# Six repeated matmuls into the free projection bank in score steps without a group

**Profile.** How to read it: one execution, slowest core, us unless ns; L and a number is a source line. 1 busy time by engine, 2 the same in 40 slices (tenths; PEclk the granted TensorE clock), 3 DMA queues, 4 the chain that set the end, 5 groups by cost and what they waited for, 6 DMA issues and landing times.

```text
span 1576.4 us, 24998 instructions; the slowest of 8 cores (1568.7 to 1576.4 us)
## 1 busy us (share of the span) xinstructions
PE 1257.8 (80%) x5952; PEld 418.4 (27%) x5952; DVE 1388.1 (88%) x2338; ACT 1329.1 (84%) x1515; POOL 752.5 (48%) x840
## 2 busy tenths in 40 slices
PE   3676679869896998669898799759885899789848
PEld 2221223223231332213232233213221232223214
DVE  5699999899899899899999799889988899889974
ACT  5689989889789899889889799879988899889842
POOL 3211102695038652495135942396137851397472
PEclk9877989979898999869999999859996899989969
DMA  8999377687854344513752237412643144233632
GB/s 241 188 177 163 75 137 175 121 140 131 247 109 133 107 155 147 121 34 108 225 123 81 77 128 189 110 33 96 226 108 80 54 160 152 70 102 107 207 115 79
DMA packets 156112, 206.17 MB, mean 131 GB/s; under 512 B 123139, under 2 KB 123139, under 8 KB 143110
## 3 DMA queue, kind: packets, MB, share of 16 engines
q1 hardware_dynamic: 154438, 185.71, 41.0%
q0 software_dynamic: 1536, 18.88, 10.1%
HBM read 170.99 MB, written 37.76 MB: 132 GB/s over the span
## 4 chain that ended last, share of the span: by engine, by line
issue 31%; PE 29%; DVE 20%; POOL 11%; ACT 5%; DMA 3%; DVEq 1%; SPq 0%; POOLq 0%; ACTq 0%
PE pacc L652 21%; DVE srow L676 7%; PE sg L584 7%; DVE srow L672 6%; POOL x_r L1028 3%; ACT srow L795 2%; DVE st L694 2%; DMA wbuf<-wscr 2%; DVE st L695 2%; PE pacc L643 1%; POOL xrT L971 1%; POOL optT L1035 1%; POOL xkT L983 1%; POOL rs_t L936 1%; ACT tmp L859 1%
## 5 line engine op out<-in xcount | busy, mean ns | idle before, releaser
L795 ACT ACTIVATE srow<-srow,nm 128x2048 f32<-128x2048 f32 x404 | 808.5, 2004 | 79.4 <-DVE srow L676 78.9
L676 DVE TENSOR_SCALAR_CACHE_REDUCE srow<-sg,nm 128x1024 f32<-128x1024 f32 x404 | 506.9, 1281 | 40.7 <-PE sg L584 37.7
L584 PE MATMUL sg<-kb,qb 64*128 64x512 bf16 x2048 | 345.0, 417 | 228.6 <-DVE srow L676 97.1
L672 DVE TENSOR_SCALAR_CACHE_REDUCE srow<-sg 128x1024 f32<-128x1024 f32 x404 | 483.8, 1221 | 29.2 <-PE sg L584 22.5
L795 ACT ACTIVATE x_ln<-x_ln,nm 128x2048 f32<-128x2048 f32 x108 | 216.9, 2008 | 53.6 <-DVE x_ln L676 53.6
L652 PE MATMUL pacc<-wbuf,optT 128*128 128x512 bf16 x928 | 229.3, 392 | 1.7
L652 PE MATMUL pacc<-hT,wbuf 128*128 128x512 bf16 x768 | 199.3, 406 | 8.4 <-DMA wbuf<-wscr 3.3
L1021 POOL TENSOR_TENSOR opb<-tmp,alpha 128x512 bf16<-128x512 f32 x56 | 58.1, 1042 | 285.7 <-DVE alpha L760 219.0
L584 PEld LDWEIGHTS sg<-kb,qb 64*128 64x128 bf16 x2048 | 64.5, 96 | 480.1 <-issue 480.1
L676 DVE TENSOR_SCALAR_CACHE_REDUCE x_ln<-sg,nm 128x1024 f32<-128x1024 f32 x108 | 138.6, 1283 | 29.2 <-PE sg L584 26.6
L652 PE MATMUL pacc<-xkT,wbuf 128*128 128x512 bf16 x544 | 140.7, 405 | 22.2 <-ACT tmp L868 16.0
(11 more groups left out here) (92 smaller groups left out, 1373.5 us busy)
## 6 DMA issues: line engine op xcount, KB each, us to landing
wbuf<-wscr SPq DMA_DIRECT2D x91, 1024.0 KB, 6.2
x_r<-x_in SPq DMA_DIRECT2D x50, 512.0 KB, 8.6
out_tm<-x_r SPq DMA_DIRECT2D x64, 256.0 KB, 2.7
wscr<-wpk POOLq DMA_DIRECT2D x14, 1024.0 KB, 12.7
hscr<-kb SPq DMA_DIRECT2D x24, 256.0 KB, 8.7
x_ln<-x_in SPq DMA_DIRECT2D x8, 512.0 KB, 11.9
srow<-x_in SPq DMA_DIRECT2D x6, 512.0 KB, 17.5
srow<-wscr SPq DMA_DIRECT2D x3, 1024.0 KB, 6.0
```

What stands on the lines that cost most here:

```text
L584: mm = e.matmul(sg[(2 * n + ab) % 3][:, h * 512:(h + 1) * 512], qb[r0:r0 + 64, qo:qo + 128], kb[r0:r0 + 64, ko + h * 512:ko + (h + 1) * 51 ...
L672: e.tensor_scalar(s_rows(r, 0), src, 1.0, BIG, op0=OP.mult, op1=OP.min, accum_out=col).then_inc(s_row, 1)
L676: e.tensor_scalar(s_rows(r, 1), src, 1.0, nm[:, (r % 4) * 2:(r % 4) * 2 + 1], op0=OP.mult, op1=OP.min, accum_out=col).then_inc(s_row, 1)
L795: e.activation(s_full(r), s_full(r), AF.Exp, bias=nm[:, (r % 4) * 2 + 1:(r % 4) * 2 + 2], scale=-1.0, accum_out=zb[:, zc:zc + 1]).then_inc ...
```

**Starting point.**

| what | value |
|---|---|
| median of 3 runs | 1582.63 us (1581.68 to 1582.98) |
| profiled execution: its time, span of its slowest core | 1577.97 us, 1576.4 us |
| spans of the 8 cores | 1568.7 to 1576.4 us |
| TensorE matmuls, busy | 1257.8 us, 80% |
| VectorE, busy | 1388.1 us, 88% |
| ScalarE, busy | 1329.1 us, 84% |
| GpSimd, busy | 752.5 us, 48% |
| mean granted TensorE clock, by core | 0.899 to 0.906 |

**Task.**

```
x = x + attn(layernorm(x))           # x: 16 x 2048 x 1024, float32
x = x + ffn(layernorm(x))

attn:  q, k, v = split(x @ w_in.T + b_in)            # 16 heads of 64
       att = softmax(q k^T / 8, over keys)           # 2048 x 2048 a head
       opt[l] = sum over m of att[l, m] * v[l]       # v of the query's own row
       out = opt @ w_out.T + b_out
ffn:   xk, xr = mixes of x and the row before it (mu_k, mu_r)
       out = sigmoid(xr @ W_r.T) * (relu(xk @ W_k.T)^2 @ W_v.T)
```

**Modification.** In blocks two to eight, a step that has no group gets an item "fill" in the list of work. Only TensorE acts on it. It waits until the bank that the next group will use has been emptied, and then does six matmuls of 128 x 128 by 512 columns into it, of the identity and a part of the keys in SBUF. Each starts its accumulation anew, and nothing reads them: the next group overwrites the bank.

```diff
@@ build_order
                 order.append(("exp", 2 * p - 1))
             if mh == 1:
                 order.append(("exp", 2 * p))
+            if w > 0 and not any(item[0] == "grp" for item in at[i]):
+                order.append(("fill", p))
             for item in at[i]:
                 add(item)
@@ block.tensor
+        done = 0
         for item in order:
             kind = item[0]
-            if kind == "score":
+            if kind == "fill":
+                w, d, lt = pair_of(item[1])
+                e.wait_ge(*ev(done - 2))
+                for m in range(6):
+                    e.matmul(pacc[done % 2][:, :], ident[:, :], kb[:, k_slot(w // 4, d) * 2048:k_slot(w // 4, d) * 2048 + 512],
+                             start=True, stop=True)
+            elif kind == "score":
...
                 g = gno[label]
+                done = g + 1
```

**Effect.** Change in run time: -1.0%.

The kernel took 1564.12 us in the median of four runs beside 1582.16 us for the kernel before. The ratio is 0.9895 with a 95% interval of 0.9877 to 0.9912, so about 17 us or 1.05% faster; the medians differ by 18 us. Ratios here leave out runs in which the granted clock of one die, or of both, was lower and the time longer (one of these four, 1628.29 us), while medians hold all runs.

What follows compares the result with a forecast made beforehand. VectorE was taken to set the pace in blocks two to eight. Savings of 11.6, about 11, 3 and 5 us make about 30; a third is taken back, 21 remain: 1561 us, range 1550 to 1576.

Steps and rivals of the forecast that it cites:

- an idle TensorE drops to the low clock: Steps without a group: after four short score matmuls TensorE stands still, clock falls to 1.2 GHz; returning group takes 3.59, not 1.90 us.
- the six matmuls fit into a step: Steps without a group: six matmuls take about 1.4 us, with scores about 2 us of a 2.5 us step.
- The feared case: Clock falls anyway: six matmuls cost 2.7 us, about 50 steps grow from 2.6 to 3.7 us, 1637 us; slower 0.09.
- Four returns after the two empty steps at 2.9 make 11.6 us: Groups returning after steps 8 and 9 in blocks four, six, seven, eight: 2.9 us saved each, 11.6 us.
- Three block ends, 3: Ends of blocks, where steps have no group: three of them save 3 us together.
- The later gaps, about 11 us at the returns and 5 in the steps themselves: Steps 18 to 29: six returns save about 11 us; 0.04 of some 130 us in gaps saves 5.
- ScalarE and the GpSimd mixing chain should take back a third: Both engines, nearly full after the change, take back a third of about 30 us, leaving 21 us.
- GpSimd mostly keep up: Blocks two to eight: VectorE sets the pace, while TensorE, ScalarE and GpSimd mostly keep up.
- The price foretold for a return: Groups returning after the later gaps: 1.5 to 2.2 us saved at each of six returns.

**Why the prediction was right, and where its sum was not.**

The main cause: the six matmuls kept TensorE at 2.4 GHz through two kinds of short pause, the last two steps of a block and steps 8 and 9, so that the first projection group behind the pause took 1.90 us where it had taken 3.59 (after steps 8 and 9 of the sixth block), and VectorE, which sets the pace, was busy 9.19 of the 10 us around that return where it had been busy 6.95. With the six matmuls in these places alone (with steps 53, 60 and 61 of the last block they are 23) the kernel took 0.9895 of the time before, the same ratio as with all 74. With one matmul in place of six the clock fell in most of these places as before and the time was 0.9992 of it, so it is the clock, not the added item or its wait.

- That an idle TensorE drops to the low clock, and that the cost is paid when the groups return: right, by the group's 3.59 and 1.90 us. The Trainium skill, "TensorE: Matmul & The Clock Gate", Part 1, has an activity monitor set the clock to half or to full rate by how busy the array has been of late. The trace agrees: its granted levels are 0.50 and 1.00 and no other.
- That the six matmuls fit into a step: right. They took 1.47 us beside 0.61 us of scores, against 1.4 us foretold, and the clock stayed at 1.00 in steps 24 to 29 of the fourth block. The feared case, six slow matmuls in a step at the low clock and about 1637 us, did not come.
- "Four returns after the two empty steps at 2.9 make 11.6 us": over-sized. They gave 1.6, 2.1, 1.6 and 2.0 us, 7.3 in all. The 2.9 was VectorE's idle time in one window of 10 us against a window of a steady stretch; what was won is nearer to the group's own 3.59 less 1.90, which is 1.69 us.
- "Three block ends, 3": under-sized in count and in price. Five blocks begin behind steps 62 and 63 without groups (the third, fourth, fifth, seventh and eighth), and they gave 1.6 to 2.3 us each, 8.9 in all.
- The later gaps, about 11 us at the returns and 5 in the steps themselves: this step failed. The steps themselves gave more, 11.5 us in steps 18 to 30, since the scores of 0.61 us instead of 1.04 no longer kept VectorE waiting. But steps 30 to 38, where the returns were to pay, became 12.1 us longer. With the six matmuls in the later gaps alone the time was 1.0011 of that before (0.9994 to 1.0028).
- "ScalarE and the GpSimd mixing chain should take back a third": the loss was of the right order for the total, 12 us against 9 or 10, but it is GpSimd alone, and it takes everything in one place and nothing in the others. The prediction had GpSimd mostly keep up, though the profile before shows it busy all of 680 to 700 us, through the end of a later gap and behind it. In the fourth block its chain of mixes begins before step 24 and takes 45.15 us with the change and 45.10 without. TensorE and VectorE now arrive at step 30 earlier, but ScalarE can empty the feed-forward groups only as GpSimd squares the ones before them, and the squares stand behind mixes in GpSimd's order. ScalarE's waits for them grew from 16.8 to 32.1 us. With half of the mixes' rows left out, from the second block's mixes on, the six matmuls were worth 33.7 us (1557.85 to 1524.15 us), and steps 30 to 38 of the fourth block then fell from 21.1 to 18.9 us; the block whose mixes were whole still gave its 1.3 us back. The price foretold for a return, 1.5 to 2.2 us, was then about met: steps 30 to 38 fell by 1.2 to 2.2 us in the third, fourth, sixth and seventh block.

So the forecast of 1561 us for a measured 1564 us rests partly on errors that cancel: too low a count and price of block ends against too high a price after steps 8 and 9, and an even discount for a loss that sits in one place. The clock mechanism was foreseen; that the number came so near was in part luck.

**What to carry to other kernels.**

Where a tuned loop has short steps with little for TensorE, look at the first real group behind them: a group that takes twice its usual time shows the price of the pause, and a few idle-time matmuls into a free bank can buy it back if they fit into the step. Before counting such a gain, ask of every gap which engine has a full queue behind it: a chain of fixed length on another engine, here 45 us of GpSimd that starts before the gap ends, swallows what is won ahead of its end. The gain of such a place can then be zero and not a fraction, so price the places one by one, and fill only those that pay.

**What the runs showed of the hardware that was not expected.**

444 full-size matmuls more on each of eight cores did not slow the other matmuls: a warm group of eight took 1.90 us with and without them. And in the kernel before the clock fell within a short pause: around steps 8 and 9 of the sixth block TensorE did nothing but scores for 5.4 us, and the scores there took 0.60, then 0.61, then 1.04 us.

GpSimd's mixes do not shrink in proportion: with 256 in place of 512 columns the first product took 615 ns on average, where it had taken 1060 ns.
